# One kernel's projection stage rebuilt: norms per token, taps read from PSUM, one block on GpSimd

### What does this kernel compute?

```python
q_in = silu(causal_dwconv(hidden_states @ Wq, wq_conv))   # 4 taps per channel
k_in = silu(causal_dwconv(hidden_states @ Wk, wk_conv))
v_in = silu(causal_dwconv(hidden_states @ Wv, wv_conv))
beta = sigmoid(hidden_states @ Wb);  res_gate = sigmoid(hidden_states @ Wres + bres)
q = l2norm(q); k = l2norm(k)          # per token and head: x * rsqrt(sum(x*x) + 1e-6)
inv = -(kb @ k.T) * strict_lower      # per chunk of 32 tokens, kb = k * beta: the Gram blocks
# then, chunk after chunk:  o_i = q_i @ S + (q_i @ k_i.T * lower) @ u_i ;  S += k_i.T @ u_i
```

### What does the change do?

The six blocks are taken in the order 5, 0, 1, 2, 3, 4. ScalarE multiplies a block's last tap on the way out of PSUM, and VectorE adds the three others straight from the PSUM bank. Block 5 is convolved on GpSimd instead, which also forms the squares. The sums of squares of q and k and the beta and gate products are packed in 32-row strips of one bank, copied, and transposed, so that roots and reciprocals work on one row per token. k is scaled when it is taken out of its transposes, transposed back for the Gram products, and stored from there; q is stored unscaled, and the scan's output is multiplied by q's reciprocal norm on VectorE (ScalarE copied it before). The order of SyncE's queue and the lags of its stages change, and its loop is written out.

```diff
+        y, yp, up, part = sb("y", [P, 2, L]), sb("yp", [P, L]), sb("up", [P, L]), sb("part", [P, L])
...
-        sq = sb("sq", [P, 4, L])
-        nrm, rn = sb("nrm", [8, L]), sb("rn", [8, L])
-        qk = sb("qk", [P, 2, 4, L])
+        sq, st = sb("sq", [P, 4, L]), sb("st", [P, L])
+        nrm, rk = sb("nrm", [P, TPS, 4, 2]), sb("rk", [P, TPS, H])
+        kk = sb("kk", [P, 2, 2, L])
...
         @block.sync
         def _(sp):
             def load(n, b):
-                past(sp, br_ready, n, 2)
+                past(sp, sums_ready, n, 2)
                 sp.dma_start(xT[:, b, :, :], xnT_d[n]).then_inc(xT_in[b], 16)
 
-            def store(n, b):
-                sp.wait_ge(br_done, n + 1)
-                sp.dma_start(tok["br"][n], br[:, b, :, :]).then_inc(b_out[b], 16)
-                sp.wait_ge(z_taken, 4 * n + 4)
-                sp.dma_start(tok["k"][n], kt[:, b, :, :]).then_inc(kv_out[b], 16)
-                sp.dma_start(tok["v"][n], vt[:, b, :, :]).then_inc(kv_out[b], 16)
+            def store_q(n, b):
+                sp.wait_ge(c_ready, 5 * n + 2)
+                sp.dma_start(qkT_d[n][:, 0:2, :], cT[:, b, 0:2, :]).then_inc(q_out[b], 16)
+
+            def store_tokens(n, b):
+                sp.wait_ge(v_taken, 2 * n + 2)
+                sp.dma_start(tok["v"][n], vt[:, b, :, :]).then_inc(v_out[b], 16)
                 for half in range(2):
                     for q in range(4):
-                        sp.dma_start(v_halves[half][n, q], vt[64 * half:64 * half + 64, b, :, 64 * q:64 * q + 64]).then_inc(kv_out[b], 16)
-                sp.wait_ge(y_taken, 8 * n + 4)
-                sp.dma_start(qkT_d[n], qk[:, b, :, :]).then_inc(qk_out[b], 16)
-                sp.wait_ge(y_taken, 8 * n + 8)
+                        sp.dma_start(v_halves[half][n, q], vt[64 * half:64 * half + 64, b, :, 64 * q:64 * q + 64]).then_inc(v_out[b], 16)
+                sp.wait_ge(br_done, n + 1)
+                sp.wait_ge(rq_ready, n + 1)
+                sp.dma_start(tok["br"][n], br[:, b, :, :]).then_inc(b_out[b], 16)
+                sp.wait_ge(k_taken, 2 * n + 2)
+                sp.dma_start(tok["k"][n], kt[:, b, :, :]).then_inc(k_out[b], 16)
+
+            def store_gram(n, b):
+                sp.wait_ge(back_taken, 2 * n + 2)
+                sp.dma_start(qkT_d[n][:, 2:4, :], kk[:, b, :, :]).then_inc(k_out[b], 16)
+                sp.wait_ge(gm_taken, 4 * n + 4)
                 for q in range(4):
                     rows = slice(CH * q, CH * q + CH)
                     for j in range(TPS):
-                        sp.dma_start(gram_d[n, q, j], gm[rows, b, j, :, rows]).then_inc(gm_out[b], 16)
-
-            pipeline(sp, B, [(0, load), (2, store)], unroll=4)
+                        sp.dma_start(gram_d[n, q, j], gm[rows, b, j, :, rows]).then_inc(g_out[b], 16)
+
+            unrolled(B, [(0, load), (1, store_q), (2, store_gram), (1, store_tokens)])
             for b in range(2):
                 m = (B - b + 1) // 2
-                for s, per in ((b_out, 16), (kv_out, 160), (qk_out, 16), (gm_out, 256)):
+                for s, per in ((q_out, 16), (v_out, 144), (k_out, 32), (b_out, 16), (g_out, 256)):
                     sp.wait_ge(s[b], per * m)
 
...
+        @block.gpsimd
+        def _(pool):
+            g = nc.gpsimd
+
+            def conv(n, b):
+                pool.wait_ge(copied, n + 1)
+                pool.sem_inc(fence_pool, 1)
+                w = c["taps"]
+                pool_chain.begin(pool, n)
+                for k in (1, 2, 3):
+                    pool.sem_inc(fence_pool, 1)
+                    pool_chain.link(g.tensor_scalar(part[:, k:], up[:, 0:L - k], w[:, ORDER[0], 3 - k:4 - k], None, ALU.mult))
+                    add = g.tensor_tensor(yp[:, k:], yp[:, k:], part[:, k:], ALU.add)
+                    if k < 3:
+                        pool_chain.link(add)
+                pool_chain.end()
+                add.then_inc(pool_conv_done, 1)
+
+            def square(i):
+
+                def f(n, b):
+                    pool.wait_ge(c_ready, 5 * n + i + 1)
+                    past(pool, sums_ready, n, 1)
+                    pool.sem_inc(fence_pool, 1)
+                    g.tensor_tensor(sq[:, i, :], cT[:, b, i, :], cT[:, b, i, :], ALU.mult).then_inc(sq_ready, 1)
+                return f
+
+            pipeline(pool, B, [(0, conv), (0, square(0)), (0, square(1)), (0, square(2)), (0, square(3))])
...
+            def conv(p):
+
+                def f(n, b):
+                    if p == 1:
+                        conv_chain.begin(dve, n)
+                    dve.wait_ge(tapped, 6 * n + p + 1)
+                    w = c["taps"]
+                    i = ORDER[p]
+                    uu, yy = banks[:, p % 2, :], y[:, p % 2, :]
+                    for k in (1, 2):
+                        conv_chain.link(v.scalar_tensor_tensor(yy[:, k:], uu[:, 0:L - k], w[:, i, 3 - k:4 - k], yy[:, k:],
+                                                               ALU.mult, ALU.add))
+                    v.scalar_tensor_tensor(yy[:, 3:], uu[:, 0:L - 3], w[:, i, 0:1], yy[:, 3:], ALU.mult, ALU.add).then_inc(conv_done, 1)
+                    if p == 5:
+                        conv_chain.end()
+                return f
+
...
+            def scales(n, b):
+                dve.wait_ge(r_turned, n + 1)
+                past(dve, br_done, n, 1)
+                bias_chain.begin(dve, n)
+                per_tile = banks[:, 7, :].rearrange("p (j e) -> p j e", j=TPS)
+                bias_chain.link(v.tensor_tensor(brp[:, :, :], per_tile[:, :, 2 * H:4 * H], bc(c["bres"][:, :], TPS, 1), ALU.add))
+                bias_chain.end()
+                v.tensor_tensor(brp[:, :, :], per_tile[:, :, CH + 2 * H:CH + 4 * H], brp[:, :, :], ALU.add).then_inc(brp_ready, 1)
+                dve.wait_ge(nrm_ready, n + 1)
+                past(dve, k_taken, n, 1, 2)
+                flat = nrm[:, :, :, :].rearrange("p j i e -> p j (i e)")
+                mark(dve, v.reciprocal(rk[:, :, :], flat[:, :, H:]), rk_ready, n)
+                before(dve, b_out, n, b, 1)
+                v.reciprocal(br[:, b, :, 2 * H:], flat[:, :, 0:H]).then_inc(rq_ready, 1)
+
+            def keys(i):
 
                 def f(n, b):
                     if i == 0:
-                        conv_chain.begin(dve, n)
-                    dve.wait_ge(u_taken, 6 * n + i + 1)
-                    earlier(dve, c_ready, n, 6, i - 1)
-                    w = c["taps"]
-                    uu, yy = u[:, i % 2, :], y[:, i % 2, :]
-                    conv_chain.link(v.tensor_scalar(yy, uu[:, 4:4 + L], w[:, i, 3:4], None, ALU.mult))
-                    for k in (2, 1):
-                        conv_chain.link(v.scalar_tensor_tensor(yy, uu[:, 1 + k:1 + k + L], w[:, i, k:k + 1], yy,
-                                                               ALU.mult, ALU.add))
-                    v.scalar_tensor_tensor(yy, uu[:, 1:1 + L], w[:, i, 0:1], yy, ALU.mult, ALU.add).then_inc(conv_done, 1)
-                    if i == 5:
-                        conv_chain.end()
-                return f
...
-            pipeline(dve, B, [(0, conv(0)), (0, conv(1)), (2, gram(0)), (2, gram(1)), (1, norms), (2, gram(2)), (2, gram(3)),
-                              (0, conv(2)), (1, unit(0)), (0, conv(3)), (1, unit(1)), (0, conv(4)), (1, unit(2)),
-                              (0, conv(5)), (1, unit(3)), (0, bias_br)], unroll=4)
+                                    banks[:, 3 + par, :].rearrange("p (h j k) -> p h j k", h=2, j=2),
+                                    bc(nb[:, tiles, par::2].rearrange("p j h -> p h j"), P, 3),
+                                    ALU.mult).then_inc(gm_taken, 1)
+                return f
+
+            pipeline(dve, B, [(0, conv(1)), (1, scales), (0, conv(2)), (1, keys(0)), (0, conv(3)), (2, gram(0)), (2, gram(1)),
+                              (0, conv(4)), (1, keys(1)), (2, gram(2)), (2, gram(3)), (0, conv(5))])
...
+            def tap(p):
 
                 def f(n, b):
...
+                    act.wait_ge(qkv_ready, 6 * n + p + 1)
+                    i = ORDER[p]
+                    if p == 0:
+                        past(act, cp_ready, n, 1)
+                        to = yp[:, :]
+                    else:
+                        earlier(act, c_ready, n, 5, (5, 0, -1, 1, 2, 3)[p])
+                        to = y[:, p % 2, :]
+                    s.activation(to, banks[:, p % 2, :], ACT.Copy, scale=c["taps"][:, i, 3:4]).then_inc(tapped, 1)
+                    if p == 0:
+                        past(act, pool_conv_done, n, 1)
+                        act.wait_ge(tapped, 6 * n + 1)
+                        s.copy(up[:, :], banks[:, 0, :]).then_inc(copied, 1)
+                return f
...
+            def take_sums(n, b):
+                act.wait_ge(sums_ready, n + 1)
+                past(act, r_turned, n, 1)
+                s.copy(st[:, :], banks[:, 2, :]).then_inc(st_taken, 1)
+
+            def norms(n, b):
```

(247 more changed lines are left out.)

54 lines of the change are left out of this document (15 added, 39 removed).

### What does the profiler show before the change?

One profiled execution on the slowest core, in us unless ns is written; L12 is line 12 of the kernel. 1 busy time (PEld: TensorE's weight loads), 2 busy tenths in 40 slices (PEclk: granted clock), 3 DMA queues, 4 the chain that ended last, 5 costly groups with the idle time before them and its releaser, 6 DMA issues. The chain is left out here.

```text
span 4295.8 us, 80970 instructions
## 1 busy us (share of the span) xinstructions
PE 3673.7 (86%) x23906; PEld 2491.9 (58%) x23906; DVE 3189.4 (74%) x8576; ACT 2031.8 (47%) x4556; POOL 1129.3 (26%) x1663
## 2 busy tenths in 40 slices
PE   1899999999997988888888699389999688888887
PEld 0566666666663444444444689378888455555554
DVE  2788888888886777777776799833334588888885
ACT  1444444445444544544543234123233477777774
POOL 0444454454440000000000000032223133333333
PEclk9999999999998888888887899689999777777777
DMA  9111111111112443343344899367667444444441
GB/s 213 52 56 56 58 55 58 57 55 59 56 54 58 108 110 103 102 116 102 107 111 116 234 324 280 126 158 177 159 168 177 124 131 138 138 138 138 138 138 44
DMA packets 743199, 514.44 MB, mean 120 GB/s; under 512 B 363656, under 2 KB 694560, under 8 KB 739872
## 3 DMA queue, kind: packets, MB, share of 16 engines
q1 hardware_dynamic: 727440, 476.21, 40.0%
q0 software_dynamic: 10752, 33.56, 2.3%
q10 hardware_dynamic: 4752, 1.50, 0.2%
HBM read 306.77 MB, written 221.12 MB: 123 GB/s over the span
## 5 line engine op out<-in xcount | busy, mean ns | idle before, releaser
L620 PE MATMUL banks<-wgu,f_xT 128*128 128x352 f32 x2048 | 642.2, 467 | 27.2 <-ACT f_xT L564 23.6
L853 PE MATMUL banks<-p_xT,wqkv 128*128 128x512 f32 x768 | 431.1, 691 | 129.6 <-DMA p_xT<-xnT_d 129.1
L620 PEld LDWEIGHTS banks<-wgu,f_xT 128*128 128x128 f32 x2048 | 380.1, 190 | 251.7 <-issue 59.2
L638 PE MATMUL banks<-wd,f_hT 128*128 128x256 f32 (+1 forms) x1536 | 377.5, 387 | 2.6 <-ACT f_hT L588 2.6
L1065 PE MATMUL banks<-l_win,l_band 128*64 128x64 f32 x4096 | 301.3, 335 | 63.2 <-DMA l_band<-bands_d 45.5
L638 PEld LDWEIGHTS banks<-wd,f_hT 128*128 128x128 f32 (+1 forms) x1536 | 280.7, 189 | 98.7 <-issue 42.5
L1065 PEld LDWEIGHTS banks<-l_win,l_band 128*64 128x64 f32 x4096 | 299.2, 168 | 65.3 <-issue 61.9
L853 PEld LDWEIGHTS banks<-p_xT,wqkv 128*128 128x128 f32 x768 | 151.5, 219 | 258.2 <-issue 233.7
L741 DVE SCALAR_TENSOR_TENSOR p_y<-p_u,taps,p_y 128x512 f32<-128x512 f32 x384 | 288.5, 751 | 13.6
L593 ACT COPY f_dn<-banks 128x256 f32<-128x256 f32 x128 | 47.7, 373 | 511.3 <-PE banks L638 511.3
L1003 POOL DMA_DIRECT2D wgu<-gram_d x16 | 8.5, 533 | 1064.5 <-POOLq L407 1061.4
(11 more groups left out here) (222 smaller groups left out, 8277.1 us busy)
## 6 DMA issues: line engine op xcount, KB each, us to landing
qkT_d<-p_qk SPq DMA_DIRECT2D x32, 1024.0 KB, 4.4
loc_d<-l_loc SPq DMA_DIRECT2D x16, 2048.0 KB, 13.4
s_qk<-qkT_d SPq DMA_DIRECT2D x64, 512.0 KB, 6.3
m_X<-loc_d SPq DMA_DIRECT2D x64, 512.0 KB, 6.5
bands_d<-taps_d SPq DMA_DIRECT2D x4, 4096.0 KB, 38.4
f_x<-in_hidden_states SPq DMA_DIRECT2D x128, 128.0 KB, 2.1
xnT_d<-f_xT SPq DMA_DIRECT2D x128, 128.0 KB, 1.8
f_keep<-in_hidden_states SPq DMA_DIRECT2D x128, 128.0 KB, 2.0
```

Of the source, the lines that this page charges most:

```text
L620: ins = t.matmul(psum[2 + 2 * m + half][:, 0:GH], xT[:, b, 2 + k, :], c["wgu"][:, k, at:at + GH], start=k == 0, stop=k == 1)
L638: ins = t.matmul(psum[1][:, 0:D], hT[0:w, b, k, :], c["wd"][0:w, k, :], start=k == 0, stop=k == 5)
L853: ins = t.matmul(psum[i % 2][:, :], c["wqkv"][:, k, i // 2, (i % 2) * P:(i % 2 + 1) * P], xT[:, b, k, :], start=k == 0, stop=k == 1)
```

### How fast was the old version?

| what | value |
|---|---|
| median of 3 runs | 4304.08 us (4299.56 to 4310.5) |
| the profiled execution | 4297.29 us, span 4295.8 us |
| first and last projection matmul (L853) | 1322.3 and 2318.0 us |
| 1500 to 2100 us: PE, VectorE, ScalarE busy | 521.56, 453.19, 293.80 of 600 us |
| granted TensorE clock in that stretch | 0.87 |
| VectorE idle ahead of a sequence's first tap (at 1818.72 us) | 8.18 us, released by ScalarE's copy |
| PE idle ahead of its first projection matmul (at 1814.13 us) | 6.33 us, released by the load of p_xT |

### Faster or slower?

The kernel now needs 9.2% more time.

The changed kernel takes 4699.4 us (median of 4 runs, 4695.42 to 4703.81) against 4302.88 us before: 1.0924 times as long, 95% interval 1.0905 to 1.0943. The profiled execution took 4695.42 us, its span is 4693.9 us.

The account below looks back on a forecast made before the run. It took the projection to be bound by a loop through SyncE's queue: 25 us of engine step, 14 to 16 of issuing and 4 of load make about 44 us, 13 more, times 32: about +410, so 4,710 us (4,590 to 4,800).

Parts of the forecast that it names:

- The cause it named: SyncE's queue in the projection: the next load goes out last, behind Gram stores awaiting VectorE's last Gram product; 13 us more per period.
- the sum: One projection period from a step's first matmul: engine work 25 us, store issuing 14 to 16, load 4; about 44 us.
- The engines' step: Projection, first matmul to VectorE's last products: 12.6 us until packed sums are turned, 1.5 for norms, about 11 on VectorE; 25 us.
- the packed sums were turned: Start of the projection step: about 12.6 us of PE work in projections, transposes and sums until this point.
- The issuing: SyncE's queue in the projection: 16 Gram stores and eleven token stores at 0.43 to 0.6 us each, 14 to 16 us.
- The load: End of the projection's period: the next sequence's load with its landing, put at 4 us.
- The place of the old Gram products: Projection before the change: VectorE's last Gram product was said to come in the first third of its step.
- The scan's output product: In the scan, now on VectorE: said to run in a gap of VectorE and cost little.
- how the time might end on the other side: Projection: much faster issuing, with GpSimd and packed sums well inside the step, gives a period near 30 us, about 4,270 us.

### Why was the prediction right?

It said 4,710 us (range 4,590 to 4,800), slower at 0.88; measured were 4699.4 us. The cause it named is the cause: SyncE issues the projection's transfers from one queue in program order, and in the changed order the load of the next sequence comes last, behind Gram stores that wait until VectorE is nearly through its step. The mean from load to load grew from 31.38 to 43.92 us, 31 times 12.54 us, or 389 of the 396.5 us lost. In one period of each kernel, the load to the first matmul took 3.8 us and then 6.0 us, from there to the store that waits 8.8 us and then 24.2 us, the issuing up to the next load 18.5 us and then 14.9 us: the wait for the step is what grew, by 15.4 us. With every store one step later in the queue and nothing else changed, so that a load lands before its readers are free (1.0 us before, in the median), the same rebuilt projection ran at 22.7 us a sequence and the kernel took 4026.84 us, faster than the kernel before.

The terms of the sum, each against the trace:

- **The engines' step, forecast 25 us.** From the first matmul to the first Gram store issued it is 2038.38 - 2014.16 = 24.2 us. Inside it, the packed sums were turned by about 11.2 us where 12.6 had been put. The packed products overlap: the eight records of the sums of squares, 128 by 32, take 0.88 us until the next group starts, where eight records of 128 by 8 into one strip took 3.53 us before (1823.96 - 1820.43). The Trainium skill's page "TensorEngine Tiling (Array Packing)", section "Theoretical Speedup", gives up to 4 times for a dimension of 32 or less; the trace agrees, at about that factor.
- **The issuing, forecast 14 to 16 us.** 2053.32 - 2038.38 = 14.94 us for 27 stores. (The prices it names, 0.43 to 0.6 us for each of 27, come to 11.6 to 16.2 us.) That this time is paid in full was shown with eight of the 16 Gram stores moved behind the load: 3.95 us of each period went, and 126.6 us of the time. The Trainium skill, "Trainium Kernel Development and Optimization", section "Key Constraints", says that issuing from several engines saves only the sequencer's issue time; that is the time which stood in this loop. No run here moved stores to another engine's queue.
- **The load, forecast 4 us.** It was undersized: 2014.16 - 2008.18 = 5.98 us from issue to first matmul, with a median landing of 5.7 us against 3.7 before. It now goes out between the stores of k and q, 0.6 us after one and 0.55 us ahead of the other, which may share its way; that was not isolated.
- **What cancelled.** That the time came out within 11 us is in part luck. In the middle of the stage the period is 45.4 us where 44 had been forecast, and the kernel before had 32.3 us there where the one period that the prediction read gave 31.1; both are low by much the same, so the difference was 12.9 against 13.1 us. It was counted 32 times, though the first two loads go out together.
- **The place of the old Gram products.** The prediction had the last one in the first third of a step. In the row below, of the kernel before, the last two start 15.5 us after the step's first matmul (1814.13) and end at 1830.83 us, past half of the period and 1.2 us before the old Gram stores' turn came at 1832.04. The stores did not wait for them; the first third is where k's token copy came, on which the old queue waited, and the sum used that one.

```profile
1829.62 1.21 DVE L779 TENSOR_TENSOR p_gm<-banks,p_nb 128x512 f32<-128x512 f32 x2
```

The scan's output product, which the prediction put at little, cost nothing that shows: from the scan's first product to the next stage it is 586.4 us, 586.8 before.

The same queue set the time before as well, as the prediction read it: with its stores alone moved a step behind its loads, the old projection fell from 32.3 to 27.3 us a sequence and the kernel to 4166.79 us. So the work that the change takes off the engines is real but was not where the time was: with the load out of the way in both, the rebuilt step is 4.6 us shorter and worth 140 us. VectorE's busy time fell from 24.3 to 15.5 us a sequence and none of that reached the end, since the loop through the queue became longer at the same time.

Two things in the prediction were not borne out. Its sentence on how the time might end on the other side, near 4,270 us, tied a quick step to issuing in a fraction of the time; what makes this kernel quick is to have the load out of the loop, with the issuing unchanged (14.8 us from the first Gram store to the load in that run too). And nothing in the sum stood for GpSimd, whose cost had not been read from any row: its taps on one block take three products of 1.57 us and three sums of 1.27 us, 9.2 us in a row with the gaps (2019.40 to 2028.58 us), and fit because ScalarE takes their result only at 2033.86 us.

The place of the Gram stores alone accounts for all of the loss. With them (and the store of k that is issued just ahead of them) one step later in the queue's order, so that their data were ready when their turn came, and with their count and the other stores left as they were, the mean from load to load fell from 43.92 to 30.62 us, a little under the 31.38 us of the kernel before, and the kernel took 4272.4 us (one run). Some 6.3 us of that is waiting that went away; most of the rest is the issuing of the 16 stores, 7.64 us, which then ran beside the step instead of behind it.

### What carries over to other kernels?

Before counting what a change takes off an engine, follow one buffer's load around: which instruction issues it, what stands ahead of it in that queue, and what those transfers wait for. Two buffers give no prefetch if the load of the next item is issued behind stores that wait for this item's step; in a queue that keeps program order, a store should be late enough that its data are ready when its turn comes, or a load early enough to land before its readers are free. The sign of such a loop is an engine share that falls while the idle time before each step's first instruction grows, with a DMA as its releaser.

### What had not been expected of the hardware

- GpSimd's product of a 128x511 tile with a per-partition scalar took 1571 ns in the mean, longer than its sum of two such tiles (1270 ns) or the square of 128x512 (1041 ns). VectorE's product with a scalar took 479 ns on 128x512.
- VectorE's taps read from PSUM cost no more than from SBUF: 741 ns on 128x511 against 751 ns on 128x512.
- After 21.66 us without work TensorE's first projection took 3.55 us for four records, the next 1.88 us: the granted clock was 0.50 in the last 14.2 us of the idle time and 0.53 over those first records, the 1.2 GHz level, and 1.00, the 2.4 GHz level, from the next group on. Over 1500 to 2100 us it fell from 0.87 to 0.76, with TensorE idle for 330 of the 600 us where it had been idle for 78.
- In the old projection with its loads early the profile has TensorE busy 600 of 600 us at a granted clock of 0.94, and its weight loads still wait for VectorE, up to 1.5 us at a time (1.47 us at 1805.66): with modelled ends of matmuls, a full share did not show that TensorE alone set the step.
